# Maximum rows in the score banks, exponentials of the fourth head's last steps in PSUM, and two vector operations placed elsewhere

**Trace summary.** The page is one execution under the profiler, slowest core; times in us unless marked ns, Lnnn a source line. Parts: engine busy times, 40 slices in busy tenths (PEclk is TensorE's granted clock), DMA queues, the critical chain, the costliest instruction groups (busy, mean ns, idle before and its releaser), DMA issues.

```text
span 3030.6 us, 31334 instructions
## 1 busy us (share of the span) xinstructions
PE 2803.8 (93%) x11232; PEld 1790.0 (59%) x11232; DVE 2060.0 (68%) x3776; ACT 919.7 (30%) x1316; POOL 610.0 (20%) x491
## 2 busy tenths in 40 slices
PE   2999989999799998979998979999899999999999
PEld 0456566665456676546666545667545566456555
DVE  8999877776747786757776765777787876523211
ACT  4668632224212223212222221222322213113221
POOL 0000043340303343023334021334311000000000
PEclk9899999999899999989999989999999999999999
DMA  4000110002200001300000310000235244420001
GB/s 108 1 1 1 41 57 1 28 14 91 73 14 1 28 1 46 111 21 15 1 29 14 115 49 14 1 28 1 90 117 150 70 144 130 125 82 33 14 1 33
DMA packets 74966, 143.63 MB, mean 47 GB/s; under 512 B 11685, under 2 KB 12108, under 8 KB 74813
## 3 DMA queue, kind: packets, MB, share of 16 engines
q1 hardware_dynamic: 69276, 129.61, 14.1%
q0 software_dynamic: 5536, 12.03, 1.2%
HBM read 130.68 MB, written 10.92 MB: 47 GB/s over the span
## 4 chain that ended last, share of the span: by engine, by line
PE 72%; DVE 17%; issue 5%; ACT 4%; DVEq 2%; DMA 1%; POOL 0%; POOLq 0%; ACTq 0%
PE ps L1707 14%; PE ps L1936 11%; PE ps L1965 10%; PE ps L1801 5%; DVE prob L1107 5%; PE ps L1910 5%; PE ps L1609 5%; PE ps L1679 4%; DVE x L1089 3%; PE ps L1627 2%; PE ps L1957 2%; DVE ps L1042 2%; PE ps L1790 2%; PE ps L1775 2%; ACT prob L1477 2%
## 5 line engine op out<-in xcount | busy, mean ns | idle before, releaser
L1707 PE MATMUL ps<-yT,w 128*128 128x416 f32 (+1 forms) x1152 | 430.1, 528 | 64.0 <-DVE qk_lo L1033 51.2
L730 POOL TENSOR_TENSOR pacc<-pacc,prob 125x628 f32<-125x628 f32 (+1 forms) x288 | 405.2, 1407 | 367.5 <-DVE prob L1126 367.5
L1477 ACT ACTIVATE prob<-prob 125x628 f32<-125x628 f32 x320 | 232.9, 728 | 581.6 <-DVE prob L1107 581.6
L1801 PE MATMUL ps<-prob,big 125*128 125x314 f32 x1280 | 392.9, 429 | 13.7 <-DVE prob L1126 12.6
L1707 PEld LDWEIGHTS ps<-yT,w 128*128 128x128 f32 x1152 | 221.4, 195 | 242.8 <-issue 220.5
L1965 PE MATMUL ps<-pieces,counts_r 125*125 125x512 f32 x1400 | 354.8, 408 | 0.0
L1126 DVE SCALAR_TENSOR_TENSOR prob<-prob,typed 125x628 f32<-125x628 f32 x320 | 260.1, 813 | 70.2 <-ACT prob L1477 68.0
L1965 PEld LDWEIGHTS ps<-pieces,counts_r 125*125 125x125 f32 x1400 | 258.4, 186 | 77.3 <-issue 17.4
L1790 PE MATMUL ps<-qk_hi 128*125 128x314 f32 x640 | 270.5, 423 | 14.9 <-DVE prob L1107 14.5
L1801 PEld LDWEIGHTS ps<-prob,big 125*128 125x128 f32 x1280 | 227.9, 190 | 78.1 <-DVE prob L1126 23.8
L1107 DVE TENSOR_TENSOR prob<-ps,shift 125x628 f32<-125x628 f32 x320 | 257.3, 804 | 21.2 <-PE ps L1792 17.7
(11 more groups left out here) (228 smaller groups left out, 4253.9 us busy)
## 6 DMA issues: line engine op xcount, KB each, us to landing
basis<-in_basis SPq DMA_DIRECT2D x160, 256.0 KB, 2.7
lite_ring<-in_basis SPq DMA_DIRECT2D x120, 256.0 KB, 2.7
w<-in_m_w SPq DMA_DIRECT2D x8, 1024.0 KB, 6.6
w<-in_wk SPq DMA_DIRECT2D x5, 1024.0 KB, 5.5
w<-in_wv SPq DMA_DIRECT2D x4, 1024.0 KB, 5.4
oT<-in_cw SPq DMA_DIRECT2D x8, 512.0 KB, 4.4
w<-in_wq SPq DMA_DIRECT2D x4, 1024.0 KB, 5.4
w<-in_wo SPq DMA_DIRECT2D x4, 1024.0 KB, 5.5
```

Of the source, the lines that this page charges most:

```text
L730: nc.gpsimd.tensor_tensor(pacc[:, c0:c0 + nn], pacc[:, c0:c0 + nn], prob[:, n % 3, p0:p0 + nn], ALU.add).then_inc(psum_done, 1)
L1477: A.activation(prob[:, n % 3, :], prob[:, n % 3, :], ACT.Exp, scale=DH ** -0.5).then_inc(exp_done, 1)
L1707: last = mm(lin_ps(job, 128, nn), weight[:, k, m * 128:(m + 1) * 128], lhs[:, k, c0:c0 + nn], start=(k == 0), stop=(k == KD - 1))
L1801: last = mm(o_halves[:, b, :], vrow[:, t, h * DH:(h + 1) * DH], prob[:, n % 3, b * QUARTER:(b + 1) * QUARTER], start=(t == 0), stop=(t == ...
```

**Old kernel.**

| what | value |
| --- | --- |
| time, median of three | 3034.12 us |
| profiled execution, own time | 3032.52 us |
| its span | 3030.6 us |
| granted TensorE clock, mean | 0.976 |
| TensorE (PE) busy | 2803.8 us, 93% |
| VectorE (DVE) busy | 2060.0 us, 68% |
| ScalarE (ACT) busy | 919.7 us, 30% |
| GpSimd (POOL) busy | 610.0 us, 20% |
| chain of waits, share of PE / DVE / ACT | 72% / 17% / 4% |
| PE idle before the column products (line 1707) until a low part was written | 55.1 us, 19 times |
| PE idle before the maximum rows (line 1813) until a low part was written | 11.0 us, 11 times |
| DVE idle before the multiplication (line 1126) until the exponential was there | 68.0 us, 91 times |

**Computes.**

```python
def _sparse_attention(x, src, dst, wq, bq, wk, bk, wv, bv, wo, bo):
    N, D = x.shape
    H, Dh = (NUM_HEADS, D // NUM_HEADS)
    q = (x @ wq + bq).reshape(N, H, Dh) * Dh ** (-0.5)
    k = (x @ wk + bk).reshape(N, H, Dh)
    v = (x @ wv + bv).reshape(N, H, Dh)
    scores = jnp.einsum('ehd,ehd->eh', q[src], k[dst])
    smax = jax.ops.segment_max(scores, src, num_segments=N)
    ex = jnp.exp(scores - smax[src])
    denom = jax.ops.segment_sum(ex, src, num_segments=N)
    attn = ex / denom[src]
    out = jax.ops.segment_sum(attn[:, :, None] * v[dst], src, num_segments=N)
    return out.reshape(N, D) @ wo + bo
...
for i in range(NUM_BLOCKS):
    y = _cond_layer_norm(x, cond, s1_w[i], s1_b[i], b1_w[i], b1_b[i])
    x = x + _sparse_attention(y, src, dst, ...)
    y = _cond_layer_norm(x, cond, s2_w[i], s2_b[i], b2_w[i], b2_b[i])
    x = x + (jax.nn.relu(y @ m_w1[i] + m_b1[i]) @ m_w2[i] + m_b2[i])
```

**Change tried.**

- The maximum rows of heads 0 to 2 go to banks 0 to 2 and the second half of every head's denominators to bank 3, with semaphores of their own; the fourth head's rows and the first halves stay in the lin banks.
- In steps 11 to 19 of the fourth head (`piped`) the exponential is written to the step's score slot in PSUM and the multiplication reads it there; the subtraction of step j + 1 is issued ahead of the multiplication of step j. The slot is given back by the multiplication, not by the subtraction.
- The low half of the bias rows (`bias_r`) is made after the second norm of a block, not before its maxima.
- In the first three blocks the mixing that stood after the last tile of the norm at the block's end is spread over the nine tiles before it.

```diff
@@ plan_block
     def max_row(h):
-        if h < HEADS:
+        if h == HEADS - 1:
             g["mrow"][h] = [w.take() for _ in range(3)]
...
-        g["den"][h] = (early, w.take())
+        g["den"][h] = early
...
+def piped(h, j):
+    return h == HEADS - 1 and T < j < 2 * T
...
+        def row_ps(h, n, g, parts, cols, c0=0):
+            if h == HEADS - 1:
+                return lin_ps(g["mrow"][h][n], parts, cols, c0)
+            return ps[0:parts, 512 * n + c0:512 * n + c0 + cols]
+
+        def den_ps(h, half, g, cols, c0):
+            if half == 0:
+                return lin_ps(g["den"][h], P, cols, c0)
+            return ps[0:P, 3 * 512 + c0:3 * 512 + c0 + cols]
...
@@ VectorE: norm_tiles
                     if t < T - 1 and beside is not None:
                         beside(t)
-                if beside is not None:
-                    beside(T - 1)
@@ VectorE: start of a block (these lines now follow norm_tiles(2 * i + 1, ...))
-                dve.wait_ge(bias_hi, i + 1)
-                V.tensor_tensor(bias_r[32:64, :], brow[32:64, 2, :], bias_r[32:64, :].bitcast(F32),
-                                ALU.subtract).then_inc(bias_made, 1)
@@ VectorE: the steps of a head
-                        shift_scores(h, j)
+                        if not piped(h, j):
+                            shift_scores(h, j)
                         if h + 1 < HEADS:
                             masked_max(h + 1, j)
+                        if piped(h, j + 1):
+                            shift_scores(h, j + 1)
                         dve.wait_ge(exp_done, at(i, EXPS, n + 1))
-                        V.scalar_tensor_tensor(out=prob[:, n % 3, 0:nn], in0=prob[:, n % 3, 0:nn], scalar=BIG,
-                                               in1=ct[:, t, c0:c0 + nn], op0=ALU.min, op1=ALU.mult).then_inc(prob_ready, 1)
+                        if piped(h, j):
+                            V.scalar_tensor_tensor(out=in_quarters(prob[:, n % 3, :]), in0=score_ps(SCORES["exp", h, j].slot),
+                                                   scalar=BIG, in1=in_quarters(ct[:, t, c0:c0 + nn]),
+                                                   op0=ALU.min, op1=ALU.mult).then_inc(prob_ready, 1)
+                        else:
+                            V.scalar_tensor_tensor(out=prob[:, n % 3, 0:nn], in0=prob[:, n % 3, 0:nn], scalar=BIG,
+                                                   in1=ct[:, t, c0:c0 + nn], op0=ALU.min, op1=ALU.mult).then_inc(prob_ready, 1)
...
@@ VectorE: mixing
                 def mix_at(t):
                     late = BASES - EARLY
-                    mix_lite(EARLY + late * t // T, EARLY + late * (t + 1) // T)
+                    n = T - 1 if i + 1 < BLOCKS else T
+                    mix_lite(EARLY + late * t // n, EARLY + late * (t + 1) // n)
@@ ScalarE
-                        A.activation(prob[:, n % 3, :], prob[:, n % 3, :], ACT.Exp, scale=DH ** -0.5).then_inc(exp_done, 1)
+                        if piped(h, j):
+                            A.activation(score_ps(SCORES["exp", h, j].slot), in_quarters(prob[:, n % 3, :]), ACT.Exp,
+                                         scale=DH ** -0.5).then_inc(exp_done, 1)
+                        else:
+                            A.activation(prob[:, n % 3, :], prob[:, n % 3, :], ACT.Exp, scale=DH ** -0.5).then_inc(exp_done, 1)
@@ TensorE: slot_free
+                        elif piped(b.h, b.j):
+                            pe.wait_ge(prob_ready, at(i, EXPS, b.h * 2 * T + b.j + 1))
                         else:
                             pe.wait_ge(shifted, at(i, EXPS, b.h * 2 * T + b.j + 1))
@@ TensorE: denominators
-                    job = g["den"][h][half]
-                    reuse(job)
+                    if half == 0:
+                        reuse(g["den"][h])
+                    else:
+                        pe.wait_ge(shifted, at(i, EXPS, (h + 1) * 2 * T))
+                        if h + 1 < HEADS:
+                            pe.wait_ge(max_done, at(i, MAXES, (h + 2) * 2 * T))
@@ TensorE: the steps of a head
+                        if j == 0 and h < HEADS - 1:
+                            pe.wait_ge(row_copied, at(i, 3 * HEADS - 3, 3 * h + 3))
+                        if j == 1 and h == HEADS - 1:
+                            pe.wait_ge(sums_read, at(i, HEADS, h))
                         exp_scores(h, j)
                         if h + 1 < HEADS:
+                            if j == 0 and h:
+                                pe.wait_ge(sums_read, at(i, HEADS, h))
```

More of the change, by code:

```diff
@@ L260, in build @@
         lin_full = sem("lin_full")
+        row_full = sem("row_full")
+        row_copied = sem("row_copied")
+        late_sums = sem("late_sums")
         lin_empty = [sem(f"lin_empty{s}") for s in range(2)]
@@ L1092, in reciprocals @@
                 def reciprocals(h, half):
-                    job, t0, t1 = g["den"][h][half], DEN_TILES[half][0], DEN_TILES[half][-1] + 1
-                    dve.wait_ge(lin_full, job.full)
-                    V.tensor_scalar(rden[:, t0:t1], lin_ps(job, P, t1 - t0, t0), 1.0e-30, None, ALU.max).then_inc(lin_empty[job.slot], 1)
+                    job, t0, t1 = g["den"][h], DEN_TILES[half][0], DEN_TILES[half][-1] + 1
+                    if half == 0:
+                        dve.wait_ge(lin_full, job.full)
+                    else:
+                        dve.wait_ge(late_sums, at(i, HEADS, h + 1))
+                    read = V.tensor_scalar(rden[:, t0:t1], den_ps(h, half, g, t1 - t0, t0), 1.0e-30, None, ALU.max)
+                    if half == 0:
+                        read.then_inc(lin_empty[job.slot], 1)
                     V.drain()
@@ L1115, in _ @@
                         dve.wait_ge(xbias_done, i + 1)
-                    for job in g["mrow"][h][-2:]:
-                        dve.wait_ge(lin_empty[job.slot], job.emptied)
+                    if h == HEADS - 1:
+                        for job in g["mrow"][h][-2:]:
+                            dve.wait_ge(lin_empty[job.slot], job.emptied)
+                    else:
+                        dve.wait_ge(row_copied, at(i, 3 * HEADS - 3, 3 * h + 3))
                     for j in range(2 * T):
@@ L1156, in _ @@
                 norm_tiles(2 * i + 1, lambda t: add_out(HEADS - 1, t))
+                dve.wait_ge(bias_hi, i + 1)
+                V.tensor_tensor(bias_r[32:64, :], brow[32:64, 2, :], bias_r[32:64, :].bitcast(F32),
+                                ALU.subtract).then_inc(bias_made, 1)
                 if i == 0:
@@ L1439, in max_row @@
                             act.wait_ge(crow_out[b], 16 * len(range(b, T, TURNED)))
-                    for n, job in enumerate(g["mrow"][h]):
+                    for n in range(3):
                         t0, t1 = 4 * n, min(4 * n + 4, T)
[L1442 to L1445, removed]
+                        if h == HEADS - 1:
+                            act.wait_ge(lin_full, g["mrow"][h][n].full)
+                        else:
+                            act.wait_ge(row_full, at(i, 3 * HEADS - 3, 3 * h + n + 1))
+                        copy = A.activation(shift[:, t0 * P:t1 * P].rearrange("o (t n) -> o t n", n=P),
+                                     row_ps(h, n, g, P, (t1 - t0) * (P + 1)).rearrange("o (t n) -> o t n", n=P + 1)[:, :, 0:P],
+                                     ACT.Copy)
+                        if h == HEADS - 1:
+                            copy.then_inc(lin_empty[g["mrow"][h][n].slot], 1)
+                        else:
+                            copy.then_inc(row_copied, 1)
                 def copy_o(h, half):
@@ L1807, in max_row @@
                     pe.wait_ge(max_ready, at(i, HEADS, h + 1))
-                    for n, job in enumerate(g["mrow"][h]):
-                        reuse(job)
+                    if h and h < HEADS - 1:
+                        pe.wait_ge(shifted, at(i, EXPS, h * 2 * T))
+                    for n in range(3):
+                        if h == HEADS - 1:
+                            reuse(g["mrow"][h][n])
                         tiles = range(4 * n, min(4 * n + 4, T))
                         for t in tiles:
-                            last = mm(lin_ps(job, P, P + 1, (t - 4 * n) * (P + 1)), mxr[:, t:t + 1].to_broadcast([P, P]), minus_ident[:],
+                            last = mm(row_ps(h, n, g, P, P + 1, (t - 4 * n) * (P + 1)), mxr[:, t:t + 1].to_broadcast([P, P]), minus_ident[:],
                                       start=True, stop=True)
-                        last.then_inc(lin_full, 1)
+                        last.then_inc(lin_full if h == HEADS - 1 else row_full, 1)
                 if i == 0:
@@ L1846, in denominators @@
                 def denominators(h, half):
-                    job = g["den"][h][half]
-                    reuse(job)
+                    if half == 0:
+                        reuse(g["den"][h])
+                    else:
+                        pe.wait_ge(shifted, at(i, EXPS, (h + 1) * 2 * T))
```

(6 more changed lines are left out.)

**Forecast.** The prediction took TensorE to set the attention stage's pace at head boundaries and between blocks, VectorE inside a head. Its terms summed as 3034 - 42 - 20 + 4 = 2976 us, between 2964 and 2994.

**Outcome.** Run time went down by 2.4%.

The kernel after took 2961.18 us (median of four runs, 2957.22 to 2962.48) against 3033.85 us (3032.72 to 3034.18) before on the same chip: ratio 0.9759, 95% interval 0.9742 to 0.9776. The profiled execution took 2960.54 us, its span is 2958.7 us.

What follows compares the result with a forecast made beforehand.

Steps and rivals of the forecast that it cites:

- the three mechanisms: Mixing off the block transition saves 42 us, rows and late sums off projection banks 20 us, fourth head's end loses 4 us.
- the first term: Block transition: with no mixing ahead of the first low parts, TensorE resumes 14 us earlier at three transitions, 42 us saved.
- the second: Head boundaries and ahead of first heads: rows and late sums leave the two projection banks, 20 us saved in all.
- the third: Fourth head's end: exponential wait goes, but the slot's later release makes steps 2.8 us, not 2.33 us; 4 us lost in all.
- its own addends: Waits removed per block: about 1.9 us at two head boundaries and 1.5 us ahead of the first head, put at 20 us.

**Why the forecast missed.**

The forecast was 2976 us, between 2964 and 2994; 2961.2 us were measured. The direction and the three mechanisms were right; the forecast was 14.8 us too long because of the sizes of its terms. Three steps failed: the first term left out the clock, the second was mis-sized, and the third is not to be seen in the time.

The main cause of the gain is a blocked VectorE at the end of the first three blocks. Four mixing operations with both operands in SBUF took 18.70 us while GpSimd prepared matrices and added the bias beside them. The last and longest of the four in the second block, in the kernel before:

```profile
1301.82 11.44 DVE L1150 SCALAR_TENSOR_TENSOR lite_acc<-lite_ring,att_w,lite_acc 128x512 f32<-128x512 f32 x1
```

The median of this operation is 0.75 us. Here it started 0.17 us after GpSimd's addition of 11.06 us, took 11.44 us and ended 0.55 us after it. The low parts of the new block's first projections, which VectorE writes and which free the projections' bank, stand behind it in the program; they started at 1313.47 us, and TensorE waited 16.02 us for the bank. With the mixing moved ahead, and nothing else changed, the kernel took 2984.2 us, 48.2 us less than the kernel before it. With the mixing left where it was and GpSimd held back until it was done, the four operations took 2.94 us and the kernel 2985.7 us, 46.8 us less.

The Trainium skill, page SBUF — State Buffer, section "SBUF: two separate sides", calls the port pair that VectorE and GpSimd share "an exclusive lock, not a bandwidth split", which a VectorE operation with two SBUF inputs needs against a GpSimd operation that reads SBUF. The traces agree: the mixing, with two SBUF inputs, was held up, and in the kernel after a low part, with one input in PSUM, started within GpSimd's 11.02 us addition and took its usual 0.65 us.

Step by step:

- The forecast put the end of these waits at 42 us, three times 14 us. The stretches with the wait became 14.07 us shorter each: right. The term that was left out is the clock. Windows of the kernel before over the second block's wait, the products behind it, and the stretch ahead of the first head (columns: the stretch and its length; busy time and count of TensorE, its weight loads, VectorE, ScalarE and GpSimd; granted clock, DMA share, GB/s):

```profile
1298.25:1314.27 16.02, 0.00 (x1) 0.03 (x1) 15.69 (x5) 1.59 (x3) 14.01 (x3) 0.57 0.00 0
1314.27:1327.17 12.90, 12.90 (x32) 6.92 (x33) 2.36 (x4) 1.83 (x3) 0.00 (x0) 0.87 0.11 41
1366.92:1390.22 23.30, 21.45 (x69) 12.24 (x67) 6.25 (x13) 4.99 (x9) 0.00 (x0) 0.93 0.14 46
```

  The same three in the kernel after:

```profile
1270.39:1272.35 1.96, 0.00 (x1) 0.03 (x1) 0.80 (x2) 1.59 (x3) 1.82 (x2) 1.00 0.00 0
1272.35:1285.30 12.95, 12.95 (x32) 6.87 (x33) 2.36 (x4) 1.82 (x3) 11.62 (x2) 0.87 0.00 0
1325.05:1344.76 19.71, 19.33 (x68) 11.34 (x67) 6.24 (x13) 4.87 (x9) 0.00 (x0) 1.00 0.15 54
```

  In the long wait TensorE's clock falls to the lower of its two levels (1.2 of 2.4 GHz): a mean of 0.57 is half speed for about 86% of the 16 us. The products behind it start on that level. At this block end that cost nothing extra, because the same 32 products ran at 0.87 after the short wait too. At the other two it did. The 32 products at the first and third block end, in the kernel before:

```profile
827.19:841.28 14.09, 14.09 (x33) 7.38 (x34) 2.37 (x4) 1.82 (x3) 0.00 (x0) 0.80 0.10 37
1800.07:1814.12 14.05, 14.05 (x33) 7.37 (x34) 2.36 (x4) 1.83 (x3) 0.00 (x0) 0.80 0.10 37
```

  All three in the kernel before with the mixing alone moved:

```profile
812.98:824.24 11.26, 11.26 (x32) 6.12 (x33) 2.36 (x4) 1.83 (x3) 10.95 (x2) 1.00 0.00 0
1282.94:1295.90 12.96, 12.96 (x32) 6.87 (x33) 2.37 (x4) 1.83 (x3) 11.62 (x2) 0.87 0.00 0
1754.72:1765.98 11.26, 11.26 (x32) 6.12 (x33) 2.37 (x4) 1.83 (x3) 10.96 (x2) 1.00 0.00 0
```

  The three groups took 41.04 us together before and 35.48 us here. These 5.6 us and the 42.2 us of the waits make 47.8 us of the 48.2 us that this kernel gained. In the kernel after, the products took 12.96, 12.96 and 11.26 us, 3.9 us less than before; other stretches ran at a higher clock as well, such as the one ahead of the first head above, 23.30 us at 0.93 and 19.71 us at 1.00. The Trainium skill, page TensorE: Matmul & The Clock Gate, section "What's actually happening", says that activity releases the throttle and that half rate is the default. The trace agrees for the long wait, at 0.57.

- The forecast put at 20 us what comes of taking the maximum rows and late sums out of the two projection banks. It added the idle times shown; its own addends, 1.9 us eight times and 1.5 us four times, give 21.2 us. With this part alone the kernel took 3007.9 us, 24.6 us less. The mis-sized term is the cost of one such wait, which is more than its idle time. The products of TensorE between the second and third head, before:

```profile
1036.18 1.15 PE L1851 MATMUL ps<-ones_f,pacc 125*125 125x1 f32 x10
1037.72 5.87 PE L1707 MATMUL ps<-yT,w 128*128 128x416 f32 x16 [0.40 <-DVE qk_lo L1033]
1043.11 0.87 PE L1813 MATMUL ps<-minus_ident,mxr 125*125 125x126 f32 x4
...
1046.31 5.85 PE L1707 MATMUL ps<-yT,w 128*128 128x416 f32 x16 [0.46 <-ACT shift L1443]
```

  The row left out holds the other six row products, 0.87 us after 1.00 us of idle time. The ten took 3.20 us up to the next projection. Without the waits they took 1.36 us: they run in one piece of 1.53 us instead of two of 0.87 us, and the next projection starts 0.17 us before its end. So 1.84 us came off where 1.46 us of idle time were shown. The denominators with their 0.40 us wait took 1.54 us up to the next projection, and 1.01 us afterwards. A whole boundary lost 2.44 us where 1.9 us were forecast, and this eight times.

- The forecast said that the new order in the fourth head loses 4 us, since a score slot comes free only after the multiplication. In the steps it does: 2.76 us a round against the forecast 2.8 us, 0.53 us more for nine steps and about as much at the head's end, in each block. In the fourth block, where both orders ran at the same clock, the new one cost 1.37 us up to the first product of the next stage. But with the old order put back the kernel took 2960.6 us, as good as the 2961.2 us of the full change. In the profiled run of that kernel the stretch behind the second block's steps ran at 0.91 of the clock, not 0.98, and took 2.43 us longer. Its runs had a mean clock of 0.983 to 0.988, those of the full change 0.987 to 0.991; the one run of each at 0.987 took 2960.6 and 2962.5 us. The step that failed is the last one, from the stretch to the whole kernel: the 4 us did not arrive in the time. The differences in the clock are large enough to cover them, and why the clock differed stays open.

The clock left out (5.6 us with the mixing alone), the waits that cost more than their idle time (4.6 us, of which 1.2 us are the forecast's own addition) and the 4 us that did not arrive come to 14.2 us of the 14.8 us. That the parts fit so closely is in part luck: runs of one kernel lie 2 to 5 us apart.

**What to carry to other kernels.**

Before moving or shortening an operation, look at what runs beside it on GpSimd: an operation with both operands in SBUF that takes far longer there than elsewhere may be waiting, though the profile counts it as busy. Look at single ones, as the mean hides them: it was 951 ns here, and 747 ns without the held-up ones, where the longest took 11.44 us. Either side can be moved, and a single wait on GpSimd's side was worth 46.8 us here. Size a removed TensorE wait by start-to-start times with and without it, not by the idle time in the bracket, and allow for the granted clock in both directions when a wait of many microseconds goes.

**What the runs showed of the hardware that was not expected.**

- An idle bracket of TensorE understates what a wait costs: 1.00 + 0.46 us shown, 1.84 us gained when both went. The rest is in the busy time: ten products in two pieces are busy for 1.74 us, in one piece for 1.53 us, and the next group then starts 0.17 us before its end.
- A wait of 1.96 us was followed by products at a clock of 0.87 at two block ends and of 1.00 at the third, in one execution of the kernel after. What decides between them was not settled.
- Taking back 0.53 us in the fourth head's steps of each block, plus as much at the head's end, did not show in the kernel's time. In the profiled runs TensorE was granted full speed in the nine steps of either order, and the clock differed behind them, in the second block 0.91 against 0.98. Why was not settled.
- The two parts of the gain, 48.2 and 24.6 us when made alone, add up to 72.8 us, with 72.7 us for the whole change. Differences of a few microseconds between runs of one kernel go with its mean clock: 2957.2 us at 0.991 and 2962.5 us at 0.987.
